# Expert rows sorted without padding: 16 dense tiles, 23 pairs of tile and expert

## What was changed

Rows are sorted by expert without gaps: expert e begins where e-1 ends, in 16 dense tiles. 23 pairs of (tile, expert) are formed (16 tiles and at most 7 borders inside tiles). Only 16 gathers, transposes and copies are made for an s, into an SBUF buffer that holds all 16 tiles of both batches. Up and down products, weights and scatters stay at 23; the up product reads its tile at an address from a register, which TensorE loads beside the expert's. Rows of a tile that aren't the pair's expert's are computed and scattered to spare rows. VectorE builds two sets of row numbers instead of one: where each tile's rows come from, and where each pair's rows go. In front of this the diff adds TILES = 16, keeps NT = TILES + 7, drops the ring of 3 transposed tiles, and adds the table "id_tile" and tiles for the new values. The dropped zero row has lost its two stores.

```diff
-            at = [(s + 1) * NT + 4 + W_RING for s in range(BATCH)]
+            at = [(s + 1) * NT + BACK - 3 + W_RING for s in range(BATCH)]
             weights(0, at[0])
             load_back(0)
...
@@ -430,19 +434,23 @@
                 for n in range(n0, n1):
                     s, j = divmod(n, NT)
                     b = s % BATCH
+                    if j >= TILES:
+                        continue
+                    m = s * TILES + j
                     if j == 0:
-                        g.wait_ge(S["zeroed"], 16 * BATCH)
                         g.wait_ge(S["row_ok"], s + 1)
                         g.wait_ge(rows_out[b], 16 * 2 * (s // BATCH + 1))
-                    if n >= RING:
-                        g.wait_ge(S["xt_tr"], n - RING + 1)
-                    g.indirect_dma_start(xs[:, n % RING, :], None, rows_scr[b],
-                                         bass.IndirectOffsetOnAxis(ap=row_from[:, b, j:j + 1], axis=0)).then_inc(xs_in[n % RING], 16)
+                    if m >= RING:
+                        g.wait_ge(S["xt_tr"], m - RING + 1)
+                    g.indirect_dma_start(xs[:, m % RING, :], None, rows_scr[b],
+                                         bass.IndirectOffsetOnAxis(ap=row_from[:, b, j:j + 1], axis=0)).then_inc(xs_in[m % RING], 16)
 
             def spread_y(n):
 
                 s, j = divmod(n, NT)
                 b = s % BATCH
+                if j == 0:
+                    g.wait_ge(S["spread_ok"], s + 1)
                 g.wait_ge(S["ysb_ok"], n + 1)
                 g.indirect_dma_start(y_scr[b], bass.IndirectOffsetOnAxis(ap=row_i[:, b, j:j + 1], axis=0),
                                      y_sb[:, b, j, :], None).then_inc(y_out[b], 16)
@@ -550,12 +558,12 @@
                 for i in range(PAIRS):
                     if i % HALF == 0:
                         pe.wait_ge(S["lanes_ok"], PAIRS * s + i + HALF)
-                    ins = pe.matmul(ROW_IDS, at_lane[:, i, :], at_tile_id[:, i].rearrange("p w j -> p (w j)"),
+                    ins = pe.matmul(ROW_IDS, at_lane[:, i, :], ids[:, i, :],
                                     start=i == 0, stop=i == PAIRS - 1)
                 ins.then_inc(S["ids_ok"], 1)
 
             used = {"y": 0, "parts": 0}
-            expert = {}
+            expert, tile = {}, {}
 
             def up(r, i):
                 n = r * RUN + i
@@ -567,22 +575,27 @@
                     s, j = divmod(n, NT)
                     if j == 0:
                         pe.wait_ge(S["expert_ok"], s + 1)
-                        load_expert(i, n)
-                    pe.wait_ge(S["xt_ok"], n + 1)
+                        load_pair(i, n)
+                    pe.wait_ge(S["xt_ok"], s * TILES + min(j, TILES - 1) + 1)
                     pe.wait_ge(w_in[n % W_RING], 32 * (n // W_RING + 1))
                     for up_bank, w, done, free in ((UP1, 0, "up1_ok", "silu_ok"), (UP3, 1, "up3_ok", "hid_ok")):
                         wait_from(pe, S[free], n)
                         for c in range(HC):
                             ins = pe.matmul(up_bank[:, c * P:(c + 1) * P], w_up[:, n % W_RING, w, c * P:(c + 1) * P],
-                                            xs_t[:, n % XT_RING, :], start=True, stop=True)
+                                            xs_t[:, bass.ds(tile[i], 1), :], start=True, stop=True)
                         ins.then_inc(S[done], 1)
 
-            def load_expert(i, n):
+            def load_pair(i, n):
                 s, j = divmod(n, NT)
+                tile[i] = pe.value_load(tile_i[0:1, s % BATCH, j:j + 1], min_val=0, max_val=BATCH * TILES - 1)
                 expert[i] = pe.value_load(expert_i[0:1, s % BATCH, j:j + 1], min_val=0, max_val=E - 1)
 
-            def turn_x(m):
-
+            def turn_x(n):
+
+                s, j = divmod(n, NT)
+                if j >= TILES:
+                    return
+                m = s * TILES + j
                 pe.wait_ge(xs_in[m % RING], 16 * (m // RING + 1))
                 wait_from(pe, S["xt_ok"], m)
                 pe.transpose(XT[:, 0:P], xs[:, m % RING, :], ident).then_inc(S["xt_tr"], 1)
@@ -605,7 +618,7 @@
                                         w2_sb[0:k, bass.ds(expert[i - 1], 1), c, :], start=c == 0, stop=c == HC - 1)
                     ins.then_inc(S["y_ok"], 1)
                 if 0 <= i < RUN and (n + 1) % NT != 0:
-                    load_expert(i + 1, n + 1)
+                    load_pair(i + 1, n + 1)
 
             def project(b, c):
                 n = b * TB + c
@@ -768,11 +781,12 @@
 
             def down(r, i):
                 n = r * RUN + i
-                if i + 2 < RUN:
-                    m = n + 2
-                    act.wait_ge(S["xt_tr"], m + 1)
-                    wait_from(act, S["up3_ok"], m - XT_RING + 1)
-                    act.activation(xs_t[:, m % XT_RING, :], XT[:, 0:P], ACT.Copy).then_inc(S["xt_ok"], 1)
+                s, j = divmod(n + 2, NT)
+                if i + 2 < RUN and j < TILES:
+                    act.wait_ge(S["xt_tr"], s * TILES + j + 1)
+                    if j == 0:
+                        wait_from(act, S["up3_ok"], (s - 1) * NT)
+                    act.activation(xs_t[:, s % BATCH * TILES + j, :], XT[:, 0:P], ACT.Copy).then_inc(S["xt_ok"], 1)
                 if 0 <= i - 1:
                     s, j = divmod(n - 1, NT)
                     act.wait_ge(S["y_ok"], n)
@@ -968,12 +982,10 @@
 
                 dve.wait_ge(S["rank_ok"], s + 1)
                 ranks = RANKS[:, 0:(TB + 1) * E].rearrange("p (t e) -> p t e", e=E)
-                link(v.tensor_scalar_add(tiles_i[:, :], ranks[:, TB, :], float(P - 1)))
-                link(v.tensor_scalar(tiles_s[:, :], tiles_i[:, :], P.bit_length() - 1, None, ALU.arith_shift_right))
-                link(v.tensor_copy(tiles_f[:, :], tiles_s[:, :]))
-                link(v.tensor_tensor_scan(tile_end[:, :], tiles_f[:, :], zeros[:, 0:E], 0.0, ALU.add, ALU.add))
-                link(v.tensor_tensor(slot0[:, :], tile_end[:, :], tiles_f[:, :], ALU.subtract))
-                link(v.scalar_tensor_tensor(slot_of[:, :, :], over_t(slot0[:, :]), float(P), ranks[:, 0:TB, :], ALU.mult, ALU.add))
+                link(v.tensor_copy(counts[:, :], ranks[:, TB, :]))
+                link(v.tensor_tensor_scan(count_end[:, :], counts[:, :], zeros[:, 0:E], 0.0, ALU.add, ALU.add))
+                link(v.tensor_tensor(slot0[:, :], count_end[:, :], counts[:, :], ALU.subtract))
+                link(v.tensor_tensor(slot_of[:, :, :], over_t(slot0[:, :]), ranks[:, 0:TB, :], ALU.add))
                 link(v.tensor_tensor(spread[:, :, :, :].rearrange(flat), chosen[:, :, :, :].rearrange(flat),
                                      slot_of[:, :, :].rearrange("p t e -> p (t e)").unsqueeze(1).to_broadcast(both), ALU.mult))
                 link(v.tensor_reduce(slot_f[:, :, :], spread[:, :, :, :], AX.X, ALU.add))
@@ -993,12 +1005,18 @@
                 v = nc.vector
 
 
-                v.tensor_scalar(tile_diff[:, :], slot_tile[:, :], c_["row_tile"], -1.0, ALU.subtract, ALU.mult)
+                link(v.tensor_tensor(slot_pair[:, :], slot_tile[:, :], index_f[:, :, :].rearrange("p k t -> p (k t)"), ALU.add))
+                v.tensor_scalar(tile_diff[:, :], slot_pair[:, :], c_["row_tile"], -1.0, ALU.subtract, ALU.mult)
                 v.tensor_tensor(lane_diff[:, :], c_["row_lane"], slot_lane[:, :], ALU.subtract)
-                link(v.tensor_tensor(at_tile[:, :, :], c_["tiles"].unsqueeze(1).to_broadcast([P, PAIRS, NT]),
-                                     slot_tile[:, :].unsqueeze(2).to_broadcast([P, PAIRS, NT]), ALU.is_equal))
+                for one_hot, tiles, at in ((at_tile, TILES, slot_tile), (at_pair, NT, slot_pair)):
+                    ins = v.tensor_tensor(one_hot[:, :, :], c_["tiles"][:, 0:tiles].unsqueeze(1).to_broadcast([P, PAIRS, tiles]),
+                                          at[:, :].unsqueeze(2).to_broadcast([P, PAIRS, tiles]), ALU.is_equal)
+                link(ins)
+                v.tensor_scalar(ids[:, :, 0:TILES], at_tile[:, :, :], c_["id_tile"], None, ALU.mult)
+                v.tensor_tensor(ids[:, :, TILES:2 * TILES], at_tile[:, :, :],
+                                c_["row_lane"].unsqueeze(2).to_broadcast([P, PAIRS, TILES]), ALU.mult)
                 for w, part in enumerate((tile_diff[:, :], lane_diff[:, :])):
-                    v.tensor_tensor(at_tile_id[:, :, w, :], at_tile[:, :, :],
+                    v.tensor_tensor(ids[:, :, 2 * TILES + w * NT:2 * TILES + (w + 1) * NT], at_pair[:, :, :],
                                     part.unsqueeze(2).to_broadcast([P, PAIRS, NT]), ALU.mult)
 
             def place_d(s):
@@ -1012,14 +1030,23 @@
 
                 dve.wait_ge(S["ids_ok"], s + 1)
                 link(v.tensor_copy(row_parts[:, :], ROW_IDS))
-                link(v.scalar_tensor_tensor(row_diff[:, :], row_parts[:, 0:NT], float(P), row_parts[:, NT:], ALU.mult, ALU.add))
```

(50 more changed lines are left out.)

## The computation

```python
scores = softmax(xf @ gate_w.T)                       # 8 experts
_, sel = top_k(scores + expert_bias, 2)
counts = zeros(8).at[sel_flat].add(1)
order = argsort(sel_flat, stable=True)                # 2048 rows a batch, sorted by expert
token_idx = order // 2
routed = xf[token_idx] * top_scores_sorted[:, None]
for e in range(8):                                    # rows starts[e]:ends[e] only
    m = ((t >= starts[e]) & (t < ends[e]))[:, None]
    xe = routed * m
    h = silu(xe @ w1[e]) * (xe @ w3[e])               # 128 -> 352
    out = out + h @ w2[e] * m                         # 352 -> 128
out = zeros_like(xf).at[token_idx].add(out)
```

## Where the time went without the edit

| | before |
|---|---|
| time, median of 3 | 390.1 us |
| the profiled execution's own time | 391.23 us |
| its span | 389.4 us |
| granted TensorE clock, mean | 0.945 |
| busy: TensorE / VectorE / ScalarE / GpSimd | 317.6 / 219.5 / 147.7 / 241.0 us |
| gathers L439, scatters L447 (92 each), GpSimd busy | 89.8 and 91.3 us |
| chain that ended last, share: TensorE / GpSimd / VectorE / DMA | 39 / 20 / 15 / 13% |

### One profiled run, no edit

How to read it: one execution, slowest core, us unless ns; L and a number is a source line. 1 busy time by engine, 2 the same in 40 slices (tenths; PEclk the granted TensorE clock), 3 DMA queues, 4 the chain that set the end, 5 groups by cost and what they waited for, 6 DMA issues and landing times.

```text
span 389.4 us, 8183 instructions
## 1 busy us (share of the span) xinstructions
PE 317.6 (82%) x2281; PEld 283.6 (73%) x2281; DVE 219.5 (56%) x808; ACT 147.7 (38%) x435; POOL 241.0 (62%) x237
## 2 busy tenths in 40 slices
PE   2546999999787999998854799998896899898770
PEld 2445989998676888877743687887785799798760
DVE  6771783222192898975684658888749522521213
ACT  2462565443323323223651333232256354343320
POOL 3216677777786777782228386868664477777730
PEclk9999999999968999999975889999999999999985
DMA  7627787776661322223038423232335586976605
GB/s 211 132 108 207 209 257 249 208 218 187 194 228 60 101 69 85 76 85 90 20 130 287 134 67 89 64 90 66 103 108 168 185 238 189 314 209 189 192 33 162
DMA packets 44201, 58.52 MB, mean 150 GB/s; under 512 B 6776, under 2 KB 38016, under 8 KB 44160
## 3 DMA queue, kind: packets, MB, share of 16 engines
q1 hardware_dynamic: 36832, 41.22, 36.2%
q0 software_dynamic: 5888, 12.07, 9.9%
q10 hardware_dynamic: 1440, 4.72, 3.3%
HBM read 46.58 MB, written 11.40 MB: 149 GB/s over the span
## 4 chain that ended last, share of the span: by engine, by line
PE 39%; POOL 20%; DVE 15%; DMA 13%; issue 7%; ACT 4%; SPq 1%; ACTq 0%; POOLq 0%; DVEq 0%
PE bank L576 14%; PE bank L604 9%; POOL xs L439 7%; POOL kv L470 7%; PE bank L636 6%; DMA xs<-rows_scr,row_from 6%; POOL y_scr L447 6%; DMA y_scr<-y_sb,row_i 2%; DMA back<-y_scr 2%; PE bank L588 2%; DVE at_lane L1006 2%; PE bank L521 2%; PE bank L532 2%; DVE hid L1032 2%; DMA consts_sb<-consts 1%
## 5 line engine op out<-in xcount | busy, mean ns | idle before, releaser
L576 PE MATMUL bank<-xs_t,w_up 128*128 128x128 f32 x1104 | 150.6, 288 | 9.5 <-DVE hid L1032 5.5
L576 PEld LDWEIGHTS bank<-xs_t,w_up 128*128 128x128 f32 x1104 | 140.1, 202 | 17.5 <-DVE hid L1032 6.6
L447 POOL DMA_INDIRECT y_scr<-y_sb,row_i x92 | 91.3, 993 | 53.3 <-ACT y_sb L779 34.7
L439 POOL DMA_INDIRECT xs<-rows_scr,row_from x92 | 89.8, 976 | 48.0 <-issue 22.4
L1032 DVE TENSOR_TENSOR hid<-silu,bank 128x384 f32<-128x384 f32 x92 | 50.7, 551 | 93.4 <-PE bank L576 88.6
L604 PE MATMUL bank<-w_sb,hid 128*128 x552 | 82.1, 287 | 3.9 <-DVE own L1107 1.8
L604 PEld LDWEIGHTS bank<-w_sb,hid 128*128 128x128 f32 x552 | 72.0, 199 | 7.4 <-issue 5.8
L767 ACT ACTIVATE silu<-bank 128x384 f32<-128x384 f32 x92 | 45.1, 490 | 59.9 <-PE bank L576 56.8
L775 ACT ACTIVATE xs_t<-bank 128x128 f32<-128x128 f32 x92 | 25.3, 276 | 48.9 <-PE bank L588 48.8
L636 PE MATMUL bank<-kv,consts_sb 128*128 128x288 f32 x128 | 38.0, 420 | 3.9 <-POOL kv L470 3.6
L779 ACT ACTIVATE y_sb<-bank 128x128 f32<-128x128 f32 x92 | 25.5, 277 | 41.1 <-PE bank L604 39.8
(11 more groups left out here) (103 smaller groups left out, 295.6 us busy)
## 6 DMA issues: line engine op xcount, KB each, us to landing
w_up<-in_L_ffn_w_dram SPq DMA_DIRECT2D x184, 176.0 KB
rows_scr<-rows ACTq DMA_DIRECT2D x8, 512.0 KB, 3.9
back<-y_scr SPq DMA_DIRECT2D x14, 256.0 KB, 4.0
xs<-rows_scr,row_from POOLq DMA_INDIRECT x92
y_scr<-y_sb,row_i POOLq DMA_INDIRECT x92
x_sb<-in_L_attn_x_dram SPq DMA_DIRECT2D x4, 256.0 KB, 4.3
w_sb<-in_L_ffn_w_dram SPq DMA_DIRECT2D x2, 512.0 KB, 7.0
out_dram<-x_sb SPq DMA_DIRECT2D x8, 128.0 KB, 2.5
```

The lines of the kernel that those rows point to most:

```text
L439: g.indirect_dma_start(xs[:, n % RING, :], None, rows_scr[b], bass.IndirectOffsetOnAxis(ap=row_from[:, b, j:j + 1], axis=0)).then_inc(xs_i ...
L447: g.indirect_dma_start(y_scr[b], bass.IndirectOffsetOnAxis(ap=row_i[:, b, j:j + 1], axis=0), y_sb[:, b, j, :], None).then_inc(y_out[b], 16)
L576: ins = pe.matmul(up_bank[:, c * P:(c + 1) * P], w_up[:, n % W_RING, w, c * P:(c + 1) * P], xs_t[:, n % XT_RING, :], start=True, stop=True)
```

## Measured

Slower: a run takes 3.7% more time than it did.

The changed kernel takes 403.4 us (median of 4 runs, 401.5 to 406.4) against 390.0 us. The ratio is 1.037, with a 95% interval of 1.028 to 1.046: slower by 13 us, where 372 was forecast. The profiled execution took 404.35 us, its span is 402.5 us.

What follows compares the result with a forecast made beforehand. Between routings GpSimd (2.56 us a tile) was taken to bound the kernel, with TensorE (2.12) close behind. 390.1 - 8 - 6 - 2 - 7 + 4 + 1 = 372 us, with 8 chances in 10 for 361 to 382.

Steps and rivals of the forecast that it cites:

- TensorE's second register load stands right before the up products; I put 1 us on it in all.: TensorE's stream ahead of the up products: the added register load was to cost 1 us in all.
- The way to slower that was named: Register load stalls TensorE before every up product: 0.3 us each, 92 pairs, 28 us, giving 399 us; slower had chance 0.06.
- the forecast's other terms (8 + 6 + 2 + 7 gained, 4 lost): Gains: first block 8 us, batch 0's attention 6, batch 1's attention 2, last block 7; loss: routing 4.
- The attention can start 8 us sooner.: First block: GpSimd has 9 us less before its last s = 0 scatter, so batch 0's attention starts about 8 us sooner.
- A chunk's turn falls by 0.8 us with its gather gone, 6 us for eight chunks.: Batch 0's attention, after turn 32: no gathers left, VectorE busy about 5.5 of 6.45 us a turn; 6 us gained.
- 2 us were forecast: Batch 1's attention: only the last two chunks lose their gather, gaining 2 us.
- The last block ends 7 us sooner.: Last block, paced by GpSimd up to a 5.41 us gather wait: without 7 gathers TensorE's rate ends it about 7 us sooner.
- Routing costs 4 us.: VectorE's routing: added steps cost 1.5 us a routing, on the path for s = 0, s = 2, partly s = 3; 4 us.
- TensorE's rate takes over from GpSimd's.: First and last blocks: with 7 gathers fewer per s, TensorE's 2.12 us a tile sets the pace instead of GpSimd's 2.56.

## Review

### Why the prediction was wrong

**The cause of the slowdown is the second register load on TensorE.** The up product's tile is chosen at run time, so TensorE reads a second number from SBUF for every pair, right ahead of the expert's. With the tile's address made constant (pairs behind an expert's border then read another tile than their own; number and order of the products stay) and both loads kept, the kernel took 398.3 us; with the tile's load taken out as well, 382.7: 15.6 us for 92 loads. The kernel before with one unused load more took 402.0 against 390.6 us, 11.4 us, with none of the change in it. A load with its two register steps takes 0.65 us from its start to the start of the next load behind it (median over the trace of the changed kernel). One is hidden, since TensorE's stream is that far ahead of its array: with one load left, a load starts at 146.17 us and its last step ends at 146.75, while the down products issued ahead of it run from 146.06 to 146.89. In the kernel before a turn is 2.12 us and has no gap. Two in a row take 1.3 us, and the array runs dry: over seven turns without a transpose a turn takes 2.34 us with two loads and the register's address, 2.30 with two loads alone, 2.01 with one. On this the Trainium skill, page "DMA: Bandwidth & Descriptors", section "Latency and other measured facts", gives a floor of about 600 ns for a tensor_load. The traces here show 0.30 us for the load instruction alone, which is below that floor, and 0.65 us with what goes with it, which is a little above; the measurement decides.

**The failed step: "TensorE's second register load stands right before the up products; I put 1 us on it in all."** It measured 15.6 us, and the address from a register another 4 to 5 us (398.3 us with the address constant against 403.4, with ranges that overlap; with the tile's load moved between the up and the down products a constant address lowered the ratio from 1.003 to 0.993). The 1 us came from no row. The rows were there: the kernel before shows 92 loads of 302 ns with 151 ns of register work behind each, in TensorE's own stream, against 0.67 us of down products to cover them. The way to slower that was named, a stall of 0.3 us before each up product, had the right mechanism and nearly the right size: 0.29 to 0.34 us where TensorE sets the pace, and more beside the attention, where the products behind the two loads start 1.36 us after the down products with two loads and 0.75 with one. Its 28 us were too much: it counted the stall in all 92 turns, also in those that wait for a routing, a read-back or weights.

**The gain was oversized too.** With one load left, the dense tiles took 382.7 us, 6.9 less than the 389.65 measured beside them (5 by the ratio, 0.987), where the forecast's other terms (8 + 6 + 2 + 7 gained, 4 lost) make 19. Of the 31 us between forecast and measured time, roughly 20 are the load and its address and roughly 12 this gain; even with one load the time would have been just above 382, the forecast's upper bound. Marks in the three traces, in us: first up product; first attention projection of batch 0; last reduction of its attention; the same two of batch 1; the expert numbers of s = 3; last down product.

| stretch between marks | before | after | after with one load |
|---|---|---|---|
| s = 0 and s = 1 up to the projection | 83.7 | 86.5 | 80.1 |
| attention, batch 0 | 57.0 | 58.8 | 54.1 |
| to batch 1's projection | 45.2 | 49.0 | 46.6 |
| attention, batch 1 | 56.9 | 59.0 | 56.9 |
| to the expert numbers of s = 3 | 28.9 | 31.2 | 30.2 |
| last tiles | 70.9 | 71.8 | 67.0 |

- *The attention can start 8 us sooner.* The read-back was first used at 98.6 us instead of 106.6 with one load: 8.0 us, as forecast. But the projection came only 4.9 us sooner (113.3 for 118.2). Between the two, GpSimd's queue is in the chain of that run: the reciprocal root of the layer norm stands behind a scatter and a gather of s = 1, the gathers that remain.

```profile
103.31 1.09 POOL y_scr L455
104.40 0.30 issue
104.71 0.99 POOL xs L445
105.70 0.03 issue
105.72 1.05 POOL rstd L429
```

- *A chunk's turn falls by 0.8 us with its gather gone, 6 us for eight chunks.* The forecast put a turn at 6.45 us; its own two starts, 141.15 and 154.08, make 6.47. With one load the last gather of that stretch starts at 123.18 us, inside the first chunk: from the first to the second reduction it takes 7.62 us, where the kernel before took 6.08. The six spacings from there on have no gather, and they are 6.11 us on the mean, for 6.60 before and 6.78 in the changed kernel. So a gather off the chain gained 0.49 us a chunk and not 0.8, because TensorE's own work then sets the loop: from 140 to 160 us it is busy (first number behind the stretch) for all of 20.00 us. The long first chunk took back half of the gain. In the changed kernel the stall of the two loads lies in that loop and turns the gain into a loss. In batch 1 nothing was gained (6.49 us a chunk before and with one load) where 2 us were forecast. The stretch with one load:

```profile
140.00:160.00 20.00, 20.00 (x126) 16.98 (x125) 18.18 (x55) 6.60 (x24) 13.09 (x11) 1.00 0.28 83
```
- *The last block ends 7 us sooner.* 3.9 us with one load. The waits for gathers went, but TensorE then stood 3.7 us at 326 us with nothing ahead of it but an unnamed wait. In the changed kernel the chain of that place runs from the last scatter of s = 2 through the read-back to the weights behind it in the same queue; that it is the same wait with one load was only argued.
- *Routing costs 4 us.* The two stretches with a routing in them grew by 1.4 and 1.3 us with one load: the size of one routing was right (1.5), that of the whole somewhat high. For s = 0 nothing was lost: the first up product came at 33.2 us, for 34.5 before.
- *TensorE's rate takes over from GpSimd's.* Right: GpSimd fell from 20% to 3% of the chain. A stall of TensorE then costs more: the second load cost 15.6 us with the dense tiles and 11.4 in the kernel before.

The earlier place of the read-back in the weight queue was not a cause: with the old order the changed kernel took 402.9 us, against 403.4.

### What to carry to other kernels

An operand chosen at run time has two prices, the load of its register and the address taken from it, and the loads stand in the stream of the engine that uses them. Count that stream too: its register instructions have rows of their own in the trace, although they don't count as busy, and two loads in a row can cost what one alone does not. If a second one is needed, put products between the two (389.8 for 403.4 us here); to gain from dense tiles the second number must not be loaded by TensorE at all, which no run here tried. And before a gain is counted as a whole instruction off the chain, look for the loop that is nearly as long: here 0.97 us off the chain gave 0.49.

### What the runs showed of the hardware

- Reading one number from SBUF into a register of TensorE holds its instruction stream for about 0.65 us: 0.30 for the load, 0.15 and 0.02 for two register steps, the rest between them.
- One such load a turn of 2.0 to 2.1 us leaves no gap. Two loads apart from each other, with products between, still cost 0.06 us a turn (2.07 against 2.01), and two in a row 0.29 (2.30, the mean of seven turns).
- The stall doesn't come evenly: with two loads in a row and constant addresses, turns alternate between 2.15 and 2.4 us, where one load has 2.01; in the kernel before with one load more, between 2.19 and about 2.45, where it had 2.12.
- An address from a register for the up products' operand added about 0.06 us a turn with the loads apart (2.13 against 2.07), 1.0% of the kernel's time, and about 0.03 with both loads in a row (16.36 against 16.13 us for seven turns). A register step of 0.05 us stands ahead of the up products with it, and not without.
- After a stall the second matmul starts 0.18 to 0.21 us after the first instead of 0.11; all later ones start 0.11 us apart, as without a stall.
